# Clustered convolution with channel gate on one core: where GpSimd's chain and table work stands in its step, who sums the tables' totals, and in which steps bands are scaled

## Chip, core and metric

One Trainium2 chip, one core. The metric is the device time of one execution in microseconds (us), lower is better. Engines: TensorE (PE in the profile), VectorE (DVE), ScalarE (ACT), GpSimd (POOL), SyncE (SP, which issues all DMAs here).

## What is computed

x is 8 images of 256 channels and 128x128 pixels. Layer 0 adds a clustering convolution of the group-normalised x; layer 1 adds a channel gate.

```python
y = einsum('nchw,dc->ndhw', gn(x), Wp) + bp           # 8 heads x (32 point + 32 value) channels
# each image: 4 regions of 64x64; each region and head: 64 centres, means of 8x8 pixels
sim = sigmoid(alpha * cos(x_point, c_point) + beta)
max_v, max_i = sim.max(axis=2), sim.argmax(axis=2)    # best centre of every pixel
agg = cat_c.at[idx].add(mv * cat_x)                   # weighted sums per centre, and their count
agg = agg[:, :-1] / agg[:, -1:]                       # the table of a region
disp = mv * agg[idx]                                  # every pixel gathers its centre's row
x = x + einsum('nchw,dc->ndhw', disp, Wm) + bm
# layer 1: s = sigmoid(w2 @ relu(w1 @ mean(diagonal DCT of gn(x)))) per channel
x = x + gn(x) * s
```

## The kernel before

The work is one stream of 512 groups G (8 images x 4 regions x 16 groups of 4 rows x 64 columns, PER = 64 groups an image, GROUPS = 16 a region), run as a software pipeline: every engine has its own loop over steps i, and in step i each does another stage of another group. The order in each loop is written out by hand, and engines wait for each other by semaphores that count groups. An engine takes its instructions in order, so what it waits for holds up all behind.

- TensorE, step i: small matmuls of the two chains (below) where they fall in this step; the similarities with the centres for G2 = i-2 (bank<-ch,yh and so on); the projection of G1 = i-1 (bank<-xh,wph first), which needs GpSimd's xl; the gather for J1 = i-21 (L1244, bank<-tab,hot_t), which needs the region's table `tab` when J1 begins a region; the values of G2; the mixing of J2 = i-22; the transposes of what was gathered (L1275); the weighted sums into bank 5 (L1289), which need GpSimd's vpart; the norms (L1302), which need ScalarE's ysq and VectorE's yl.
- GpSimd, step i: vpart of G3 = i-3 (L676); the scaling of one band of finished rows if one is due (`fin`, L682); chain, table and centre work if due; xl of G0 = i (L722), the low part of x; vals of G2 (L729), which needs ScalarE's first vpart; dl of J1 (L736), which needs ScalarE's copies of the gathered rows.
- fp32 products are made of three passes with a high and a low part, which is why xl, dl, yl and vpart exist.

A region's table is made 3 to 5 steps after its last group was projected. TensorE closes the sums in step 18 + 16R (R counts regions; they read the groups up to i-3). In step 19 + 16R ScalarE copied the totals from PSUM (`hold_totals`, L816), GpSimd added their three parts, made the count `den` (`table_mean`, L591 to L596), VectorE inverted it (L1069), and GpSimd multiplied, added the bias and wrote the table's first of three bf16 parts (L599, L601, L581, L585). In step 20 + 16R GpSimd wrote the other two (`table_rest`, L581, L585, L581) and told of it with s_tab. In step 21 + 16R TensorE's gather reads them. Modulo 16 these are steps 3, 4 and 5. `centres_low` for the next region, four subtractions, is in step 9 (mod 16).

Two chains of short operations pass between the engines once an image, one link a step, by two lists: `fold_at` (for image n: channel sums, group variance and reciprocal root, weights scaled by ScalarE in `fold_weights`, bias, centres and their normalising) and `gate_at` (sums of the finished image, variance, the two small layers, scale and offset). Both tell each engine what to do at link 0, 1, 2, ... Finished rows go to DRAM (`mixed`), and are loaded back as 32 bands an image when its gate is known, scaled by GpSimd and stored, two buffers (`fin`); `scale_at` says in which steps. The last image's bands are held in memory (`hold_band`) and scaled at the very end by ScalarE and VectorE. SyncE's order in a step: transposes of the one-hot rows, loads of x, store of mixed rows, the load of a band, loads of chunks for the next image's channel sums, holds, the store of a band.

Of the kernel before, what the change touches and what calls it, by code (L numbers as in the profile page):

```python
# [8 lines left out]
ALU = mybir.AluOpType  # L9
# [30 lines left out]
def cluster_block(nc, x, wp_t, bp_col, bv_diag, wm_t, bm_col, alpha, beta, w1_t, w2_t, first_centre, out):  # L40
# [19 lines left out]
    STEPS = NG + ADD + 9  # L60
# [27 lines left out]
    def fold_at(i):  # L88

        return [(n, i - (PER * n - 16)) for n in range(1, N) if 0 <= i - (PER * n - 16) < 16]  # L90

    def gate_at(i):

        start = [PER * n + PER + ADD - 1 + (n == N - 1) for n in range(N)]
        return [(n, i - start[n]) for n in range(N) if 0 <= i - start[n] < 7]

    SCALE0 = PER + ADD + 8

    def scale_at(i):

        return [(n, (i - PER * n - SCALE0) // 2) for n in range(N - 1)
                if 0 <= i - PER * n - SCALE0 < 2 * BANDS and (i - PER * n - SCALE0) % 2 == 0]

    ctx = ExitStack()
    with ctx:
# [51 lines left out]
        held = crs[:, 0:KT * AGG].rearrange("p (k q c) -> p k q c", k=KT, q=PARTS)  # L157
# [180 lines left out]
        fold_links, gate_links = (2, 6, 7, 8, 9), (2, 4, 5)  # L338
# [15 lines left out]
        def _(sp):  # L354
# [90 lines left out]
            for i in range(STEPS):  # L445
# [6 lines left out]
                for n, b in scale_at(i + 2):  # L452
                    load_band(n * BANDS + b, n, b, n * BANDS + b - 2)
# [5 lines left out]
                for n, b in scale_at(i - 1):  # L459
                    u = n * BANDS + b  # L460
                    sp.wait_ge(s_scaled, upto(u))
                    store_band(u, n, b, [fin[:, u % 2, f] for f in range(2)])

# [14 lines left out]
        def _(pool):  # L478
# [109 lines left out]
            def table_mean(R):  # L588
                n, r = R // 4, R % 4
                pool.wait_ge(s_tread, upto(R))  # L590
                pool.tensor_tensor(total, held[:, :, 0], held[:, :, 1], ALU.add)  # L591
                pool.drain()
                pool.tensor_tensor(total, total, held[:, :, 2], ALU.add)
                pool.drain()
                pool.tensor_scalar(den[:, :, :], total[:, :, CH:CH + 1], 1.0, None, ALU.add).then_inc(s_den, 1)
                pool.tensor_tensor(aggf[:, :, :], total[:, :, 0:CH], cvd[:, n % 2, r], ALU.add)  # L596
                pool.drain()
# [74 lines left out]
            for i in range(STEPS):  # L672
# [12 lines left out]
                for n, link in fold_at(i):  # L685
                    if link == 0:
                        pooled_blocks(n)
                    if link == 2:
                        read("fold", n, 0)
                        variance(gst1, var1, tm1, s_var)  # L690
                    if link == 4:
                        group_rstd(n)
                    if link == 6:
                        kept_bias(n)
                    if link == 7:
                        squared_centres(n)
                    if link in (11, 12, 13):
                        normalised(n, link - 11)
                    if link == 15:
                        centres_low(4 * n)  # L700
                for n, link in gate_at(i):
                    if link == 1:
                        image_sums(n)
                    if link == 2:
                        read("gate", n, 0)
                        variance(gst2, var2, tm2, s_gvar)
                    if link == 3:
                        gate_input(n)
                    if link == 6:
                        gate_scale(n)  # L710
                R = (i - 19) // GROUPS
                if (i - 19) % GROUPS == 0 and 0 <= R < 4 * N:
                    table_mean(R)
                R = (i - 20) // GROUPS
                if (i - 20) % GROUPS == 0 and 0 <= R < 4 * N:
                    table_rest(R)
                R = (i - 1 + CENTRE_LEAD) // GROUPS
                if (i - 1 + CENTRE_LEAD) % GROUPS == 0 and R < 4 * N and R % 4:
                    centres_low(R)
# [10 lines left out]
                if on(J1):  # L730
                    pool.wait_ge(s_dh, upto(J1))
                    pool.wait_ge(s_o, upto(before(J1)))
                    if J1 == late + 1:
# [3 lines left out]
                                       ALU.subtract).then_inc(s_dl, 1)  # L737


        @block.scalar  # L740
        def _(act):
# [72 lines left out]
            def hold_totals(R):  # L814
                act.wait_ge(s_agg, upto(R * GROUPS + GROUPS - 1))
                nc.scalar.activation(held.rearrange("p k q c -> p (k q c)"),  # L816
                                     a_ps.rearrange("p k c -> p (k c)"), ACT.Copy, scale=keep_s).then_inc(s_tread, 1)

# [20 lines left out]
            for i in range(STEPS):  # L839
# [19 lines left out]
                R = (i - 19) // GROUPS  # L859
                if (i - 19) % GROUPS == 0 and 0 <= R < 4 * N:  # L860
                    hold_totals(R)
# [28 lines left out]
                for n, link in fold_at(i):  # L890
# [6 lines left out]
                    if link == 7:  # L897
                        centres(n)
                    if link == 8:
                        centre_values(n)  # L900
                    if link == 10:
                        centre_norms(n)
                    if link == 14:
                        centres_high(4 * n)
                for n, link in gate_at(i):
                    if link == 5:
# [30 lines left out]
                for n, link in gate_at(i):  # L937
                    if link == 2:
# [18 lines left out]
        def _(dve):  # L957
# [40 lines left out]

            def region_statistics(n, r):
# [15 lines left out]
            for i in range(STEPS):  # L1015
# [33 lines left out]
                for n, link in fold_at(i):  # L1049
# [3 lines left out]
                    if link == 6:  # L1053
                        projected("fold", n, 1)
                        folded_bias(n)
                    if link == 9:
                        projected("fold", n, 4)
                        centre_squares(n)
                for n, link in gate_at(i):
                    if link == 2:  # L1060
                        projected("gate", n, 0)
                        V.tensor_copy(gst2.rearrange("p k e -> p (k e)"), f_ps[:, 0:4]).then_inc(s_fr, 1)
                    if link == 4:
# [280 lines left out]
```

## Time and profile before

| | before |
|---|---|
| median of 3 runs | 4753.57 us (4753.42 to 4755.43) |
| profiled execution | 4749.32 us |
| its span, first to last instruction | 4747.4 us |
| TensorE busy | 4436.3 us, 93% |
| VectorE, ScalarE, GpSimd busy | 76%, 70%, 68% |
| mean granted clock of TensorE | 0.98 |

The profile is of one execution. The span is the time from its first instruction to its last. A group's row gives its line in the kernel, the engine, the operation, what it writes and reads, how often it ran, busy time and mean duration. In rows in order of time the first number is the start, the second the duration of the row's instructions from first to last, and in brackets stands how long the engine had been idle and what ended that. Matmuls are pipelined, so their rows overlap.

### The profile page before, as it was taken

How to read it: one execution, taken by the hardware profiler on the slowest of the kernel's cores; microseconds unless marked ns; L12 is line 12 of the kernel's file. 1: busy time of each engine (PE TensorE's matmuls, PEld its weight loads, DVE VectorE, ACT ScalarE, POOL GpSimd, SP SyncE). 2: the span in 40 equal slices, each digit the busy share in tenths (PEclk: the TensorE clock that was granted, in tenths of full speed). 3: DMA queues.
4: the chain of work that ended last, by engine and by line, in shares of the span. 5: the costliest groups of instructions: out<-in, count | busy, mean ns of one | idle time of the engine just before them, and what ended most of it. 6: DMA issues, size and time to landing. Idle time of an engine off the chain costs nothing.

```text
span 4747.4 us, 141619 instructions
## 1 busy us (share of the span) xinstructions
PE 4436.3 (93%) x51792; PEld 4259.2 (90%) x51792; DVE 3599.6 (76%) x7894; ACT 3326.7 (70%) x8843; POOL 3219.1 (68%) x3519
## 2 busy tenths in 40 slices
PE   2888999999999999999999999999999999999992
PEld 2788999999999999999999999999999999999982
DVE  5766778887887878887788878887788777777763
ACT  5766677777777777777777767777777776666652
POOL 2555666676777777777777767777777777777762
PEclk8999999999999999999999999999999999999996
DMA  5544455586877778777777767777678776666668
GB/s 182 126 100 110 113 121 129 136 189 165 186 189 186 181 169 189 184 189 178 174 189 181 190 164 182 190 186 187 162 187 191 186 167 145 155 150 156 155 153 261
DMA packets 1823073, 798.83 MB, mean 168 GB/s; under 512 B 1629216, under 2 KB 1629616, under 8 KB 1822384
## 3 DMA queue, kind: packets, MB, share of 16 engines
q1 hardware_dynamic: 1822384, 789.77, 68.7%
q8 instruction: 417, 6.83, 0.6%
q14 instruction: 272, 2.23, 0.2%
HBM read 395.15 MB, written 260.05 MB: 138 GB/s over the span
## 4 chain that ended last, share of the span: by engine, by line
PE 70%; POOL 13%; issue 6%; POOLq 4%; ACT 3%; DMA 2%; SPq 1%; DVE 1%; ACTq 0%; DVEq 0%
PE bank L1136 48%; PE bank L1302 8%; PE bank L1244 6%; PE bank L1289 4%; POOL xl L722 3%; PE bank L1275 3%; POOL vals L729 2%; POOL dl L736 2%; POOL vpart L676 2%; POOL fin L682 2%; DMA out<-fin 1%; DMA chunk<-x 1%; ACT xh L874 1%; ACT ysq L865 1%; POOLq L579 0%
## 5 line engine op out<-in xcount | busy, mean ns | idle before, releaser
L722 POOL TENSOR_TENSOR xl<-xr,xh 128x512 fp32r<-128x512 f32 x512 | 654.7, 1279 | 584.4 <-ACT xh L874 569.9
L729 POOL TENSOR_TENSOR vals<-vals,vpart 128x528 f32<-128x528 f32 x512 | 614.8, 1201 | 519.2 <-ACT vpart L915 519.1
L1036 DVE TENSOR_TENSOR gath<-bank,mv 128x512 f32<-128x512 f32 x503 | 347.9, 692 | 622.9 <-PE bank L1244 622.0
L1021 DVE TENSOR_REDUCE rank<-bank 128x8 f32<-128x512 f32 x1024 | 694.8, 690 | 94.4 <-PE bank L1136 81.5
L849 ACT ACTIVATE yh<-bank,bpf 128x256 fp32r<-128x256 f32 x1024 | 428.4, 469 | 364.6 <-PE bank L1136 363.7
L1136 PE MATMUL bank<-xh,wph 128*128 128x256 f32 x2048 | 583.8, 285 | 92.7 <-POOL xl L722 58.8
L1046 DVE TENSOR_TENSOR hot<-bank,rank 128x512 bf16<-128x512 f32 x1024 | 655.6, 682 | 0.0
L676 POOL TENSOR_TENSOR vpart<-vals,vpart 128x528 bf16<-128x528 f32 x512 | 611.6, 1194 | 64.6 <-ACT vpart L843 64.5
L736 POOL TENSOR_TENSOR dl<-dsq,dh 128x512 fp32r<-128x512 f32 x503 | 649.6, 1291 | 6.6 <-ACT dsq L917 6.4
L889 ACT ACTIVATE dh<-bank 128x512 fp32r<-128x512 f32 x503 | 299.8, 596 | 481.8 <-PE bank L1275 481.5
L1136 PE MATMUL bank<-ch,yh 128*128 128x256 f32 x2048 | 620.9, 303 | 0.0
L1136 PE MATMUL bank<-wph,xh 128*128 128x256 f32 x2048 | 612.0, 299 | 0.0
L1136 PE MATMUL bank<-dh,wmh 128*128 128x256 f32 x2012 | 571.4, 284 | 11.1 <-POOL dl L736 11.1
L1136 PE MATMUL bank<-cl,yh 128*128 128x256 f32 x2048 | 574.2, 280 | 0.0
L1136 PE MATMUL bank<-xl,wph 128*128 128x256 f32 x2048 | 573.9, 280 | 0.0
L1136 PE MATMUL bank<-xh,wpl 128*128 128x256 f32 x2048 | 573.7, 280 | 0.0
L1136 PE MATMUL bank<-ch,yl 128*128 128x256 f32 x2048 | 572.5, 280 | 0.0
L1136 PE MATMUL bank<-dh,wml 128*128 128x256 f32 x2012 | 570.8, 284 | 0.0
L1136 PE MATMUL bank<-dl,wmh 128*128 128x256 f32 x2012 | 570.4, 283 | 0.0
L1136 PE MATMUL bank<-wpl,xh 128*128 128x256 f32 x2048 | 569.7, 278 | 0.0
L1136 PE MATMUL bank<-wph,xl 128*128 128x256 f32 x2048 | 569.5, 278 | 0.0
L1302 PE MATMUL bank<-hsum,ysq 128*128 128x4 f32 x4096 | 536.3, 254 | 34.5 <-DVE yl L1077 31.9
(204 smaller groups left out, 13241.6 us busy)
## 6 DMA issues: line engine op xcount, KB each, us to landing
xr<-x SPq DMA_DIRECT2D x1024, 128.0 KB, 2.5
mixed<-xr SPq DMA_DIRECT2D x480, 256.0 KB, 2.6
chunk<-x SPq DMA_DIRECT2D x448, 256.0 KB, 3.9
fin<-mixed SPq DMA_DIRECT2D x448, 256.0 KB, 3.8
out<-fin SPq DMA_DIRECT2D x896, 128.0 KB, 3.4
xr<-x SPq DMA_DIRECT2D x64, 256.0 KB, 6.6
hot_t<-hot SPq DMA_TRANSPOSE x1024, 2.5
out<-hot_t SPq DMA_DIRECT2D x18, 512.0 KB, 6.0
```

The source lines that it names most:

```text
L676: pool.tensor_tensor(vpart[:, 2], vals[:, G3 % 2], vpart[:, 1], ALU.subtract).then_inc(s_v3, 1)
L722: pool.tensor_tensor(xl[:, G0 % 2], xr[:, G0 % SLOTS], xh[:, G0 % 2].bitcast(F32), ALU.subtract).then_inc(s_xl, 1)
L729: pool.tensor_tensor(vals[:, G2 % 2], vals[:, G2 % 2], vpart[:, 0], ALU.subtract).then_inc(s_r1, 1)
L736: pool.tensor_tensor(d_low[:, :, :], d_all[:, :, :], d_high[:, :, :].bitcast(F32), ALU.subtract).then_inc(s_dl, 1)
L849: op = nc.scalar.activation(yh[:, m], y_ps[:, m], ACT.Identity, bias=b[:, m:m + 1])
L889: nc.scalar.activation(d_high[:, :, :], d_bank[:, :].rearrange("p (m f) -> p m f", m=M), ACT.Copy)
L1021: op = V.tensor_reduce(rank[:, t], sims[t], axis=AX.X, op=ALU.max)
L1036: V.tensor_tensor(g_out.rearrange("p (a c) -> p a c", c=CH) if J1 >= late and J1 % 2 else gath[:, :].rearrange("p (a c) -> p a c", c=CH), ...
L1046: V.tensor_tensor(hot[:, G2 % 2, t].rearrange("p (h s) -> p h s", h=HEADS), sims[t], rank[:, t].rearrange("p (h o) -> p h o", o=1).broadca ...
L1136: op = mm(out, a, b, start=i == 0, stop=i == len(passes) - 1)
L1244: op = mm(g_bank[:, c:c + 64], hot_t[:, J1 % HOTS, kt, t * P:(t + 1) * P], tab[:, J1 // GROUPS % 2, part, kt].rearrange("p j c -> p (j c)" ...
L1302: op = mm(n_ps[:, c:c + HPM], ysq[:, m, t * P:(t + 1) * P], hsum[:, :, 0], start=True, stop=True)
```

## The change

GpSimd's chain, table and centre work is issued last in its step, behind dl, where it was issued behind the band and ahead of xl. The three parts of the totals are summed by one VectorE reduction from PSUM (`totals`), which also makes den, adds the centres' values and inverts den; ScalarE's copy and four GpSimd operations go. Several links move by a step: after link 6 the fold's go one later, and the whole fold starts one step earlier, so links up to 6 run a step earlier than before and the later ones in the same step; the gate's take ten steps for seven. Bands are scaled in steps 1, 2, 5, 7, 9, 11, 13, 15 (mod 16) instead of all odd ones, and end two steps later; SyncE loads a band behind the store of another instead of ahead of chunks and holds. The loop has three more steps at its end, 547 for 544.

```diff
--- before.py
+++ after.py
@@ -87,19 +87,21 @@
...
-        return [(n, i - (PER * n - 16)) for n in range(1, N) if 0 <= i - (PER * n - 16) < 16]
+        return [(n, i - (PER * n - 17)) for n in range(1, N) if 0 <= i - (PER * n - 17) < 17]
...
-        return [(n, i - start[n]) for n in range(N) if 0 <= i - start[n] < 7]
-
-    SCALE0 = PER + ADD + 8
+        return [(n, i - start[n]) for n in range(N) if 0 <= i - start[n] < 10]
+
+    SCALE0 = PER + 2 * GROUPS
+    SCALED = (1, 2, 5, 7, 9, 11, 13, 15)
...
-        return [(n, (i - PER * n - SCALE0) // 2) for n in range(N - 1)
-                if 0 <= i - PER * n - SCALE0 < 2 * BANDS and (i - PER * n - SCALE0) % 2 == 0]
+        return [(n, (i - PER * n - SCALE0) // GROUPS * len(SCALED) + SCALED.index((i - PER * n - SCALE0) % GROUPS))
+                for n in range(N - 1) if 0 <= i - PER * n - SCALE0 < 2 * BANDS
+                and (i - PER * n - SCALE0) % GROUPS in SCALED]
...
@@ -449,8 +450,6 @@
...
-                for n, b in scale_at(i + 2):
-                    load_band(n * BANDS + b, n, b, n * BANDS + b - 2)
...
@@ -460,6 +459,8 @@
...
                     store_band(u, n, b, [fin[:, u % 2, f] for f in range(2)])
+                for n, b in scale_at(i + 2):
+                    load_band(n * BANDS + b, n, b, n * BANDS + b - 2)
...
@@ -587,14 +588,6 @@
...
             def table_mean(R):
                 n, r = R // 4, R % 4
-                pool.wait_ge(s_tread, upto(R))
-                pool.tensor_tensor(total, held[:, :, 0], held[:, :, 1], ALU.add)
-                pool.drain()
-                pool.tensor_tensor(total, total, held[:, :, 2], ALU.add)
-                pool.drain()
-                pool.tensor_scalar(den[:, :, :], total[:, :, CH:CH + 1], 1.0, None, ALU.add).then_inc(s_den, 1)
-                pool.tensor_tensor(aggf[:, :, :], total[:, :, 0:CH], cvd[:, n % 2, r], ALU.add)
-                pool.drain()
                 pool.wait_ge(s_rec, upto(R))
...
@@ -682,41 +675,6 @@
                     op.then_inc(s_scaled, 1)
-                for n, link in fold_at(i):
...
-                if (i - 1 + CENTRE_LEAD) % GROUPS == 0 and R < 4 * N and R % 4:
-                    centres_low(R)
                 if on(G0):
@@ -735,6 +693,41 @@
                     _, d_all, d_high, d_low, _ = weighted_set(J1)
                     pool.tensor_tensor(d_low[:, :, :], d_all[:, :, :], d_high[:, :, :].bitcast(F32),
                                        ALU.subtract).then_inc(s_dl, 1)
+                for n, link in fold_at(i):
+                    if link == 0:
+                        pooled_blocks(n)
+                    if link == 2:
+                        read("fold", n, 0)
+                        variance(gst1, var1, tm1, s_var)
+                    if link == 4:
+                        group_rstd(n)
+                    if link == 7:
+                        kept_bias(n)
+                    if link == 8:
+                        squared_centres(n)
+                    if link in (12, 13, 14):
+                        normalised(n, link - 12)
+                    if link == 16:
+                        centres_low(4 * n)
+                for n, link in gate_at(i):
+                    if link == 1:
+                        image_sums(n)
+                    if link == 3:
+                        read("gate", n, 0)
+                        variance(gst2, var2, tm2, s_gvar)
+                    if link == 4:
+                        gate_input(n)
+                    if link == 8:
+                        gate_scale(n)
+                R = (i - 19) // GROUPS
+                if (i - 19) % GROUPS == 0 and 0 <= R < 4 * N:
+                    table_mean(R)
+                R = (i - 20) // GROUPS
+                if (i - 20) % GROUPS == 0 and 0 <= R < 4 * N:
+                    table_rest(R)
+                R = (i - 1 + CENTRE_LEAD) // GROUPS
+                if (i - 1 + CENTRE_LEAD) % GROUPS == 0 and R < 4 * N and R % 4:
+                    centres_low(R)
@@ -810,11 +803,6 @@
...
-            def hold_totals(R):
-                act.wait_ge(s_agg, upto(R * GROUPS + GROUPS - 1))
-                nc.scalar.activation(held.rearrange("p k q c -> p (k q c)"),
-                                     a_ps.rearrange("p k c -> p (k c)"), ACT.Copy, scale=keep_s).then_inc(s_tread, 1)
...
@@ -894,16 +879,16 @@
...
                     if link == 5:
                         fold_weights(n)
-                    if link == 7:
+                    if link == 8:
...
-                    if link == 5:
+                    if link == 7:
                         gate(n)
...
@@ -995,6 +980,22 @@
...
+            def totals(R):
+
+                n, r = R // 4, R % 4
+                dve.wait_ge(s_agg, upto(R * GROUPS + GROUPS - 1))
+                dve.wait_ge(s_tab, upto(R - 1))
+                if n and r == 0:
+                    dve.wait_ge(s_cen, upto(n))
+                V.tensor_reduce(total, a_ps.rearrange("p k (q c) -> p k c q", q=PARTS), axis=AX.X, op=ALU.add
+                                ).then_inc(s_tread, 1)
+                dve.wait_ge(s_tread, upto(R))
+                V.tensor_scalar(den[:, :, :], total[:, :, CH:CH + 1], keep_s, 1.0, ALU.mult, ALU.add
+                                ).then_inc(s_den, 1)
+                V.scalar_tensor_tensor(aggf[:, :, :], total[:, :, 0:CH], keep_s, cvd[:, n % 2, r], ALU.mult, ALU.add)
+                dve.wait_ge(s_den, upto(R))
+                V.reciprocal(den[:, :, :], den[:, :, :]).then_inc(s_rec, 1)
...
@@ -1050,23 +1051,22 @@
...
                 if (i - 19) % GROUPS == 0 and 0 <= R < 4 * N:
-                    dve.wait_ge(s_den, upto(R))
-                    V.reciprocal(den[:, :, :], den[:, :, :]).then_inc(s_rec, 1)
+                    totals(R)
...
```

The order of GpSimd's instructions is the first place, the two steps in which a table is made, 3 and 4 (mod 16), in a region of the third image. L676, L722, L729 and L736 are vpart, xl, vals and dl. Before, from the table's mean in step 3 to xl of step 4:

```order
L599 TENSOR_TENSOR aggf<-aggf,den 128x128
L601 TENSOR_TENSOR aggf<-aggf,bvd 128x128
L581 CAST tab<-aggf 64x4x32 x2
L585 TENSOR_TENSOR aggf<-aggf,tab 64x128 x2
L722 TENSOR_TENSOR xl<-xr,xh 128x512
L729 TENSOR_TENSOR vals<-vals,vpart 128x528
L736 TENSOR_TENSOR dl<-dsq,dh 128x512
L676 TENSOR_TENSOR vpart<-vals,vpart 128x528
L581 CAST tab<-aggf 64x4x32 x2
L585 TENSOR_TENSOR aggf<-aggf,tab 64x128 x2
L581 CAST tab<-aggf 64x4x32 x2
L722 TENSOR_TENSOR xl<-xr,xh 128x512
```

And now, from behind step 3's dl to vpart of step 5 (L592 was L599, L594 L601, L582 L581, L586 L585; L669 is vpart, L680 xl, L687 vals, L694 dl):

```order
L592 TENSOR_TENSOR aggf<-aggf,den 128x128
L594 TENSOR_TENSOR aggf<-aggf,bvd 128x128
L582 CAST tab<-aggf 64x4x32 x2
L586 TENSOR_TENSOR aggf<-aggf,tab 64x128 x2
L669 TENSOR_TENSOR vpart<-vals,vpart 128x528
L680 TENSOR_TENSOR xl<-xr,xh 128x512
L687 TENSOR_TENSOR vals<-vals,vpart 128x528
L694 TENSOR_TENSOR dl<-dsq,dh 128x512
L582 CAST tab<-aggf 64x4x32 x2
L586 TENSOR_TENSOR aggf<-aggf,tab 64x128 x2
L582 CAST tab<-aggf 64x4x32 x2
L669 TENSOR_TENSOR vpart<-vals,vpart 128x528
```

The table's mean moved from ahead of step 3's xl to behind its dl, its rest from ahead of step 4's xl to behind step 4's dl, the last work before step 5. Ahead of the first row there stood before the band (L682) and the four operations L591 to L596, which are gone from this step.

The second place is VectorE in step 3 of the same region. Before:

```order
L1036 TENSOR_TENSOR gath<-bank,mv 128x512
L1046 TENSOR_TENSOR hot<-bank,rank 128x512 x2
L1069 RECIPROCAL den<-den 128x4
L1073 RECIPROCAL mv<-ez 128x16
L1077 SCALAR_TENSOR_TENSOR yl<-bank,bpf,yh 128x256 x2
```

And now:

```order
L1037 TENSOR_TENSOR gath<-bank,mv 128x512
L1047 TENSOR_TENSOR hot<-bank,rank 128x512 x2
L991 TENSOR_REDUCE csq<-bank 128x132
L994 TENSOR_SCALAR den<-csq,cols 128x4
L996 SCALAR_TENSOR_TENSOR aggf<-csq,cols,cvd 128x128
L998 RECIPROCAL den<-den 128x4
L1073 RECIPROCAL mv<-ez 128x16
L1077 SCALAR_TENSOR_TENSOR yl<-bank,bpf,yh 128x256 x2
```

VectorE's one reciprocal (L1069 before, L998 now) has three operations ahead of it, the first of which reads PSUM; all four stand between hot and mv.

## Rows read from the trace of the kernel before

**Rows 1.** The page, part 4: chain that ended last, by engine.
```profile
PE 70%; POOL 13%; issue 6%; POOLq 4%; ACT 3%; DMA 2%; SPq 1%; DVE 1%; ACTq 0%; DVEq 0%
```
**Rows 2.** TensorE in order of time, plain steps: gathers and the sums.
```profile
1364.43 0.87 PE L1244 MATMUL bank<-tab,hot_t 128*128 128x64 bf16 x24
...
1372.79 0.87 PE L1244 MATMUL bank<-tab,hot_t 128*128 128x64 bf16 x24
...
1376.92 0.56 PE L1289 MATMUL bank<-vpart,hot 128*64 128x99 bf16 x16
```
**Rows 3.** GpSimd in order of time, the same step as the gather at 1364.43.
```profile
1367.56 1.28 POOL L722 TENSOR_TENSOR xl<-xr,xh 128x512 fp32r<-128x512 f32 x1 [2.26 <-ACT xh L874]
...
1371.22 1.29 POOL L736 TENSOR_TENSOR dl<-dsq,dh 128x512 fp32r<-128x512 f32 x1
1372.48 1.19 POOL L676 TENSOR_TENSOR vpart<-vals,vpart 128x528 bf16<-128x528 f32 x1
```
**Rows 4.** TensorE in order of time, gathers of steps 3 and 4.
```profile
1389.68 0.87 PE L1244 MATMUL bank<-tab,hot_t 128*128 128x64 bf16 x24
...
1398.27 0.39 PE L1136 MATMUL bank<-xh,wph 128*128 128x256 f32 x1 [1.07 <-POOL xl L722]
...
1399.79 0.87 PE L1244 MATMUL bank<-tab,hot_t 128*128 128x64 bf16 x24
```
**Rows 5.** GpSimd in order of time, steps 3 and 4.
```profile
1394.01 0.40 POOL L599 TENSOR_TENSOR aggf<-aggf,den 128x128 f32<-128x128 f32 x1
...
1395.90 0.91 POOL L585 TENSOR_TENSOR aggf<-aggf,tab 64x128 f32<-64x128 f32 x2
...
1400.57 1.21 POOL L676 TENSOR_TENSOR vpart<-vals,vpart 128x528 bf16<-128x528 f32 x1
...
1403.72 0.62 POOL L581 CAST tab<-aggf 64x128 bf16<-64x128 f32 x2
```
**Rows 6.** VectorE in order of time, step 3.
```profile
1391.20 1.28 DVE L1046 TENSOR_TENSOR hot<-bank,rank 128x512 bf16<-128x512 f32 x2
1393.49 0.18 DVE L1069 RECIPROCAL den<-den 128x4 f32<-128x4 f32 x1 [1.02 <-POOL den L595]
```
**Rows 7.** TensorE in order of time, gathers around two other long steps.
```profile
2002.06 0.87 PE L1244 MATMUL bank<-tab,hot_t 128*128 128x64 bf16 x24
...
2012.56 0.87 PE L1244 MATMUL bank<-tab,hot_t 128*128 128x64 bf16 x24
...
2304.56 0.87 PE L1244 MATMUL bank<-tab,hot_t 128*128 128x64 bf16 x24
...
2313.52 0.87 PE L1244 MATMUL bank<-tab,hot_t 128*128 128x64 bf16 x24
```
**Rows 8.** In order of time, the fold's weights scaled: TensorE's gather, GpSimd's dl.
```profile
1685.25 0.87 PE L1244 MATMUL bank<-tab,hot_t 128*128 128x64 bf16 x24
...
1693.84 1.27 POOL L736 TENSOR_TENSOR dl<-dsq,dh 128x512 fp32r<-128x512 f32 x1
```
**Rows 9.** List of waits, TensorE: us in total, times, longest.
```profile
PE bank L1155 <- ACT ws L784: 12.8, 8, 5.0
```
**Rows 10.** Stretches: length, busy PE, PEld, DVE, ACT, POOL, granted clock, DMA, GB/s.
```profile
303.90:307.30 3.40, 3.40 (x28) 3.31 (x29) 1.79 (x4) 1.65 (x6) 1.19 (x1) 0.52 0.02 5
255.23:259.40 4.17, 1.49 (x13) 1.48 (x13) 2.13 (x5) 1.06 (x3) 1.59 (x2) 1.00 0.37 124
259.40:263.00 3.60, 3.60 (x50) 3.60 (x49) 2.69 (x7) 2.87 (x8) 1.26 (x2) 1.00 0.23 46
1693.00:1696.40 3.40, 3.40 (x15) 3.11 (x14) 0.40 (x1) 1.66 (x6) 3.27 (x3) 0.54 0.80 240
```
**Rows 11.** The tail in order of time: a hold by SyncE, GpSimd's last bands.
```profile
4647.52 2.03 SPq L429 DMA_DIRECT2D hot_t<-mixed  x4
...
4686.94 1.52 POOL L682 TENSOR_SCALAR fin<-fin,small 128x512 f32<-128x512 f32 x2 [0.72 <-DMA fin<-mixed]
4692.50 1.51 POOL L682 TENSOR_SCALAR fin<-fin,small 128x512 f32<-128x512 f32 x2 [4.05 <-DMA fin<-mixed]
```

More of the change, by code:

```diff
@@ L59, in cluster_block @@
     BLOCKS = H // CS
-    STEPS = NG + ADD + 9
+    STEPS = NG + ADD + 12
     xf = x.rearrange("n (k p) h w -> n p k h w", p=P)
@@ L156, in cluster_block @@
         crs = sb("crs", [P, M * 4 * CENTRES])
-        held = crs[:, 0:KT * AGG].rearrange("p (k q c) -> p k q c", k=KT, q=PARTS)
         total = csq[:, K * P:K * P + KT * (CH + 1)].rearrange("p (k c) -> p k c", k=KT)
@@ L336, in cluster_block @@
         block = ctx.enter_context(nc.Block())
-        fold_links, gate_links = (2, 6, 7, 8, 9), (2, 4, 5)
+        fold_links, gate_links = (2, 7, 8, 9, 10), (3, 6, 7)
         order, step_of = {}, {}
@@ L684, in _ @@
                     op.then_inc(s_scaled, 1)
-                for n, link in fold_at(i):
[L686 to L694, printed above, removed]
-                    if link == 7:
[L696 to L717, printed above, removed]
-                if (i - 1 + CENTRE_LEAD) % GROUPS == 0 and R < 4 * N and R % 4:
-                    centres_low(R)
                 if on(G0):
@@ L858, in _ @@
                                          ).then_inc(s_ez, 1)
-                R = (i - 19) // GROUPS
-                if (i - 19) % GROUPS == 0 and 0 <= R < 4 * N:
-                    hold_totals(R)
                 if on(G1):
@@ L896, in _ @@
                         fold_weights(n)
-                    if link == 7:
+                    if link == 8:
                         centres(n)
-                    if link == 8:
+                    if link == 9:
                         centre_values(n)
-                    if link == 10:
+                    if link == 11:
                         centre_norms(n)
-                    if link == 14:
+                    if link == 15:
                         centres_high(4 * n)
                 for n, link in gate_at(i):
-                    if link == 5:
+                    if link == 7:
                         gate(n)
@@ L937, in _ @@
                 for n, link in gate_at(i):
-                    if link == 2:
+                    if link == 3:
                         estimate(s_gvar, n, log2, var2, rstd2, s_grstd)
@@ L1052, in _ @@
                         V.tensor_copy(gst1.rearrange("p k e -> p (k e)"), f_ps[:, 0:4]).then_inc(s_fr, 1)
-                    if link == 6:
+                    if link == 7:
                         projected("fold", n, 1)
                         folded_bias(n)
-                    if link == 9:
+                    if link == 10:
                         projected("fold", n, 4)
@@ L1059, in _ @@
                 for n, link in gate_at(i):
-                    if link == 2:
+                    if link == 3:
                         projected("gate", n, 0)
                         V.tensor_copy(gst2.rearrange("p k e -> p (k e)"), f_ps[:, 0:4]).then_inc(s_fr, 1)
-                    if link == 4:
+                    if link == 6:
                         projected("gate", n, 1)
@@ L1107, in _ @@
                         dve.drain().then_inc(s_gsum, 1)
-                    if link == 5:
+                    if link == 7:
                         dve.wait_ge(s_gexp, upto(n))
```

## Prediction

> **What bounds the kernel now.** I read the page first. Its chain that ended last lies on TensorE for 70% of the span and on GpSimd for 13% [rows 1]: TensorE sets the pace, and GpSimd is what holds it up where it stands. Then I took the order of time on TensorE in a plain stretch. The gathers (L1244), one a step, start 8.36 us apart, with no idle time between [rows 2]. So a step of the steady state is 8.36 us of TensorE, and what the change can move is only what is in excess of it. I count times in a step from the start of its gather, and call steps by their number mod 16.
>
> In that frame GpSimd runs xl at 3.13 to 4.41, dl ends at 8.08, and vpart of the next step begins at once [rows 3]. The deadlines are TensorE's: dl is done 0.28 us before the next gather starts, and vpart's end, 0.88 after that gather, is 3.25 us ahead of the sums that read it (L1289, at 4.13) [rows 2, 3]. xl is read by the projection that stands some 1.5 us ahead of the next gather [rows 4], at about 6.9, so it has 2.5 us to spare.
>
> The table steps are the largest excess. From the gather of step 3 to that of step 4 there are 10.11 us [rows 4], though 8.36 and 0.17 for the extra clearing matmul are TensorE's own: 1.58 us are lost, 1.07 of them as idle time until GpSimd's xl [rows 4], which stood behind the table's chain.
>
> **The change, part by part.** *Tables: the wait that goes.* xl no longer stands behind the table. The mean, now from L599's operation to L585's, took 2.80 us (1394.01 to 1396.81) [rows 5]. At the close of step 3 it begins at about 8.6 (dl a little late, as VectorE is) and ends at 11.4, which is 2.75 in step 4; vpart follows and ends at about 4.0, the sums want it at 4.13. It fits with 0.1 us in hand. VectorE used to wait 1.02 us for GpSimd's den and then take 0.18 for the reciprocal, ending 1.19 us after hot [rows 6]. Now it does the totals itself: 396 elements from PSUM (two compares of 512 take 1.28 [rows 6]; I take 0.56), then three short ones of 0.17, 0.28 and 0.18, 1.2 in all. That is the same moment, so yl, which TensorE reads, is neither earlier nor later; I keep 0.15 us of loss. ScalarE's copy of the totals goes, and has slack anyway. Gain: 31 tables x 1.43 = 44.3 us.
>
> *Tables: the wait that comes.* The rest of the table took from 1401.77 to 1404.34 = 2.57 us [rows 5]. Before, it ran ahead of xl in step 4, and the table was ready nearly four microseconds before its first reader, the gather of step 5 (1399.79 + 8.36). Now it stands behind dl, which ends at 8.08; it ends at 10.65, and the gather of step 5 is due at 8.36. GpSimd can't begin it sooner: dl comes from ScalarE's copies of what TensorE transposed in the same step. So TensorE, which takes its work in order, idles 2.3 us, and with the refilling of its pipeline I take 2.45 us. Behind the gather stand all of TensorE's matmuls of the step; nothing covers this. In 24 of the 31 tables inside the loop: 58.8 us.
>
> In the other seven, one per image, two things fall together: the next image's weights are scaled by ScalarE in step 52 of the image instead of 53, which is the step of the table's rest. Where they ran before, they pushed dl's end to 9.86 us after the gather [rows 8]. In step 52 the table is then ready at 9.86 + 2.57 = 12.4, and TensorE loses 4.2 us up to that gather. (The reciprocal root of the group is in step 51 now, behind the same GpSimd queue as the mean: vpart comes some 1.2 us late for the sums. This is part of the 4.2, not on top, since the gather waits for the absolute time.) 7 x 4.2 = 29.4 us. Together the new waits cost 88.2.
>
> *Other chain work at the close.* Where the gate's input and the centres' low half met, a step took 10.50 us, of which 0.25 are small matmuls: 1.9 lost [rows 7]; with the image sums two steps earlier I take 2 us x 7 = 14. Steps with a part of normalising, or the low half of a new image, lose 0.6 each (2304.56 to 2313.52) [rows 7]: 12 x 0.6 = 7.2. For 14 steps with a lone low half I put half of that, 4; for the group's root 2. TensorE waited 12.8 us for the scaled weights, 8 times [rows 9]; one more step between them ends seven waits of 1.11, with refilling 9. For VectorE's late yl in six tables 2. All these fit in the 3.25 us ahead of the sums, since each is under 3.3 us long. Together 38 us gained.
>
> *Bands.* They leave steps 3 and 4, and so keep vpart's slack free there. Two of them now stand in adjacent steps (1 and 2), and SyncE, which stores a band and then waits for the landing before it loads the next, holds back what is behind it by some 3 us once per 16 steps: the next transposes have about 4 us. I put nothing. In the tail, where SyncE paces the steps, a hold takes 2.03 us [rows 11] and now runs while the store lands: four times, 8 us gained. But one more band stands in front of the gate's last link, and bands come 5.56 us apart there (4686.94 to 4692.50) [rows 11]. Net 2.5 gained. The three added steps cost nothing by themselves.
>
> *Clock.* The matmuls before the fold's, with the 1.11 us wait, leave TensorE at a granted clock of 0.54 over 1693.0 to 1696.4, so mostly the lower level of 1.2 GHz [rows 10]; six images have such a stretch, 1.4 us each. Without the wait I take them as gone: 8.4. The new waits are longer. After one of 3.88 us the clock was 0.52 over 3.4 us [rows 10], which costs about 1.6 us. After one of 2.68 us (255.23 to 257.91) it stayed at 1.00 [rows 10]. So a new wait of 2.4 may do either: the bounds are 0 and 31 x 1.6 = 50. I take 18, in the middle, since the fold shows a fall after a shorter wait and the seven longer ones are near 3.88: 28.8.
>
> Sum: -44.3 + 88.2 - 38 - 2.5 - 8.4 + 28.8 = +23.8 us. The profiled execution took 4749.3, 1.9 more than its span; with the change 4773.1. The median of the runs is 4.3 above the profiled one, so **4777 us**.
>
> **Rivals.**
> *VectorE stands behind GpSimd.* The third operation of the totals reads two tensors of SBUF, and no VectorE operation in the loop before does; so no row prices it beside GpSimd. It would start at 3.4 after the gather, while xl runs 3.13 to 4.41 [rows 3]. If it had to wait for xl's end, yl, and with it TensorE, would be 0.85 late in 31 tables: +26 us, 4803. For it: the totals fall into xl's time in every table. Against it: nothing; the rows show GpSimd's durations steady, but beside VectorE operations of another kind.
> The Trainium skill (SBUF — State Buffer, Who interferes with whom) says that a VectorE instruction with two SBUF inputs and a GpSimd instruction that reads SBUF exclude each other for their whole length, the first to start winning. By that rule the time would be this rival's; no row here shows it.
>
> *The clock holds.* If no wait of 2.4 to 4.2 us brings the clock down, 28.8 go: 4749, no change. The 2.68 us case speaks for it, the 3.88 case against it for the long ones.
>
> *The table fits, and the change is faster.* If the table's rest were ready at the gather, only gains would stand: 4777 - 88 - 29 = 4660. It turns on one moment: dl must end by 8.36 - 2.57 = 5.8 after the gather of step 4, where it ends at 8.08. GpSimd does idle before vals, but waits for ScalarE there, which waits for VectorE and TensorE of the same step, and the change takes nothing from these in step 4. So little speaks for it.
>
> *Queue.* If SyncE's adjacent bands make chunks late for VectorE, 28 places at about 1 us: 4805.
>
> **How the numbers follow.** Forecast 0.53, its own range 4757 to 4800 by the number of clock falls and the tail's 8 us either way; VectorE behind GpSimd 0.18; queue 0.06; the clock holds 0.15; the table fits 0.08. A measurement can tell about 0.2%, 9.5 us, from no change. Slower by more than that: 0.47 of the forecast, 0.18 and 0.06, together 0.71; within: 0.06 of the forecast and 0.10 of the clock's case; faster: its other 0.05, and the 0.08. The range, with both ends of the clock's cost and VectorE's case: 4743 to 4806.
>
> **What would show it.** Right: the list of waits has TensorE L1244 waiting for GpSimd's tab some 31 times, about 2.3 us each, the longest near 4; the 1.07 waits for xl are gone; the gathers of steps 4 and 5 lie about 10.8 apart, those of steps 3 and 4 8.7. Stretches of granted clock near 0.5 behind some of these waits. VectorE's third operation of the totals begins with the second's end, or (rival) with xl's. Wrong: no TensorE wait for tab, or waits under 1 us.

## The result and the profile after

The changed kernel takes 4795.56 us (median of 4 runs, 4792.79 to 4804.2) against 4753.49 before (4751.91 to 4755.43): ratio 1.0091, 95% interval 1.0074 to 1.0109. It is slower by 42 us, inside the range given and on the side forecast, but 18.6 us above the predicted 4777. The profiled execution took 4794.37, 45.1 more than the one of before, where the sum said 23.8.

Head of the page, busy time by engine, and the chain that ended last, of the changed kernel:

```profile
span 4792.4 us, 141491 instructions
...
PE 4439.1 (93%) x51792; PEld 4272.5 (89%) x51792; DVE 3654.8 (76%) x7990; ACT 3310.0 (69%) x8811; POOL 3176.6 (66%) x3391
...
PE 80%; POOL 4%; issue 3%; DVE 3%; POOLq 3%; DMA 2%; ACT 2%; SPq 2%; ACTq 0%; DVEq 0%
```

Against [rows 1], GpSimd left the chain (13% to 4%), TensorE has 80% of it, and yet the time is longer: the chain says who held the end at each moment, not how long the road is. The list of TensorE's waits (us in total, times, longest) is what tells:

```profile
PE bank L1244 <- POOL tab L582: 82.8, 32, 7.3
...
PE bank L1302 <- DVE yl L1077: 53.0, 51, 2.7
...
PE bank L1136 <- POOL xl L680: 13.4, 1, 13.4
...
PE bank L1289 <- POOL vpart L669: 8.0, 8, 1.4
PE bank L1155 <- ACT ws L777: 5.0, 1, 5.0
```

The same three waits in the kernel before:

```profile
PE bank L1136 <- POOL xl L722: 58.8, 49, 13.4
...
PE bank L1302 <- DVE yl L1077: 31.9, 27, 2.7
...
PE bank L1244 <- POOL tab L581: 4.8, 1, 4.8
```

31 of the 32 waits for tab are the forecast ones; the longest is that of the last table, in the tail, where the kernel before had its one. The waits for xl are gone from the loop but for the first, and of those for the scaled weights [rows 9] one is left. The line for yl was not forecast. TensorE's norms wait for VectorE's yl 24 times more than before, and 30 of the 51 waits are now in step 3, nearly all of 0.89 us.

The table's two steps in order of time. TensorE:

```profile
1406.49 0.87 PE L1244 MATMUL bank<-tab,hot_t 128*128 128x64 bf16 x24
...
1412.24 1.03 PE L1302 MATMUL bank<-hsum,ysq 128*128 128x4 f32 x8 [0.89 <-DVE yl L1077]
...
1417.57 0.87 PE L1244 MATMUL bank<-tab,hot_t 128*128 128x64 bf16 x24
...
1428.70 0.86 PE L1244 MATMUL bank<-tab,hot_t 128*128 128x64 bf16 x24 [2.62 <-POOL tab L582]
```

VectorE in step 3:

```profile
1408.01 1.28 DVE L1047 TENSOR_TENSOR hot<-bank,rank 128x512 bf16<-128x512 f32 x2
1409.20 0.56 DVE L991 TENSOR_REDUCE csq<-bank 128x132 f32<-128x396 f32 x1
1409.80 1.11 DVE L994 TENSOR_SCALAR den<-csq,cols 128x4 f32<-128x4 f32 x1
1410.83 0.34 DVE L996 SCALAR_TENSOR_TENSOR aggf<-csq,cols,cvd 128x128 f32<-128x128 f32 x1
1411.09 0.17 DVE L998 RECIPROCAL den<-den 128x4 f32<-128x4 f32 x1
```

GpSimd in the same two steps:

```profile
1409.62 1.27 POOL L680 TENSOR_TENSOR xl<-xr,xh 128x512 fp32r<-128x512 f32 x1 [2.11 <-ACT xh L859]
...
1423.54 1.21 POOL L687 TENSOR_TENSOR vals<-vals,vpart 128x528 f32<-128x528 f32 x1 [1.57 <-ACT vpart L900]
1424.70 1.30 POOL L694 TENSOR_TENSOR dl<-dsq,dh 128x512 fp32r<-128x512 f32 x1
...
1427.94 0.62 POOL L582 CAST tab<-aggf 64x128 bf16<-64x128 f32 x2
```

Step 4 is as worked out: dl, then the rest of the table, then 2.62 us of waiting and 11.13 us from gather to gather. (This table is among the longer ones; in most plain tables the wait is 2.2 to 2.3 us and the step 10.8.) Step 3, which was to fall from 10.11 to 8.7 us, takes 11.08. L994 works on four elements a partition and takes 1.11 us. It begins 0.18 us after xl has begun on GpSimd and ends with it (1410.91 and 1410.89).

What follows the yl wait is slow too. Two stretches (length, busy PE, PEld, DVE, ACT, POOL, granted clock, DMA, GB/s), one behind that wait in step 3, one in step 4:

```profile
1413.00:1418.00 5.00, 5.00 (x42) 4.96 (x42) 3.08 (x8) 2.81 (x9) 4.04 (x7) 0.66 1.07 280
1423.00:1427.00 4.00, 3.08 (x27) 2.88 (x26) 2.39 (x6) 3.49 (x11) 3.12 (x5) 1.00 0.60 172
```

The granted clock is 0.66 over 5 us, so for a part of them the lower level of 1.2 GHz. A step 3 without such a fall takes 9.5 us, one with it 11.1.

Step lengths, each from one start of the values' first matmul (bank<-wph,xh, right behind the gather) to the next, summed by kind over both traces. The fold's weights fall in step 52 of an image, which is a step 4; image 8 has no fold, so one of the seven there is a plain table:

| steps | before | after | difference |
|---|---|---|---|
| step 3, 28 of images 2 to 8 | 285.5 | 282.5 | -3.0 |
| step 4, 21 without the fold | 175.5 | 227.6 | +52.1 |
| step 52 of an image, 7, six of them with the fold's weights | 61.0 | 89.0 | +27.9 |
| the step behind those, 7 | 84.9 | 75.0 | -9.9 |
| gate chain, 49 | 434.0 | 419.9 | -14.1 |
| step 9 (low half), 21 | 180.1 | 175.6 | -4.5 |
| last steps of an image, 55 | 465.6 | 458.5 | -7.1 |
| all others | | | +1.5 |
| image 1 | 584.4 | 588.4 | +4.0 |
| behind the start of the last group's values | 166.3 | 164.2 | -2.1 |

This makes +44.8, and the spans differ by 45.0.

### The profile page after: what moved, and what is told of

Its sections match the earlier page's. It is cut to its first block, busy times and chain, and to the rows that moved or that the text cites. A ratio compares the mean times of both kernels' runs of the same rounds, so it can differ in the third digit from the quotient of the medians.

```text
span 4792.4 us, 141491 instructions
## 1 busy us (share of the span) xinstructions
PE 4439.1 (93%) x51792; PEld 4272.5 (89%) x51792; DVE 3654.8 (76%) x7990; ACT 3310.0 (69%) x8811; POOL 3176.6 (66%) x3391
## 4 chain that ended last, share of the span: by engine, by line
PE 80%; POOL 4%; issue 3%; DVE 3%; POOLq 3%; DMA 2%; ACT 2%; SPq 2%; ACTq 0%; DVEq 0%
PE bank L1136 54%; PE bank L1302 9%; PE bank L1244 7%; PE bank L1289 4%; PE bank L1275 4%; POOLq L580 1%; POOL xl L680 1%; POOL vals L687 1%; DVE hot L1047 1%; DMA chunk<-x 1%; POOL vpart L669 1%; DMA out<-fin 1%; DVE yl L1077 1%; POOL tab L582 1%; DVE den L994 1%
## 5 line engine op out<-in xcount | busy, mean ns | idle before, releaser
L680 POOL TENSOR_TENSOR xl<-xr,xh 128x512 fp32r<-128x512 f32 x512 | 654.6, 1278 | 635.6 <-ACT xh L859 635.4
L687 POOL TENSOR_TENSOR vals<-vals,vpart 128x528 f32<-128x528 f32 x512 | 615.4, 1202 | 661.6 <-ACT vpart L900 661.1
L669 POOL TENSOR_TENSOR vpart<-vals,vpart 128x528 bf16<-128x528 f32 x512 | 611.6, 1194 | 74.4 <-ACT vpart L831 58.5
L694 POOL TENSOR_TENSOR dl<-dsq,dh 128x512 fp32r<-128x512 f32 x503 | 650.3, 1293 | 9.3 <-ACT dsq L902 9.3
L1302 PEld LDWEIGHTS bank<-hsum,ysq 128*128 128x128 f32 x4096 | 498.9, 191 | 89.9 <-issue 59.1
```

The source lines that it names most:

```text
L669: pool.tensor_tensor(vpart[:, 2], vals[:, G3 % 2], vpart[:, 1], ALU.subtract).then_inc(s_v3, 1)
L680: pool.tensor_tensor(xl[:, G0 % 2], xr[:, G0 % SLOTS], xh[:, G0 % 2].bitcast(F32), ALU.subtract).then_inc(s_xl, 1)
L687: pool.tensor_tensor(vals[:, G2 % 2], vals[:, G2 % 2], vpart[:, 0], ALU.subtract).then_inc(s_r1, 1)
L694: pool.tensor_tensor(d_low[:, :, :], d_all[:, :, :], d_high[:, :, :].bitcast(F32), ALU.subtract).then_inc(s_dl, 1)
L1302: op = mm(n_ps[:, c:c + HPM], ysq[:, m, t * P:(t + 1) * P], hsum[:, :, 0], start=True, stop=True)
```

## Experiments

Theories: **A**, the place of the table's rest, behind dl, costs TensorE some 2.5 us a table. **B**, GpSimd has too much work in that step, wherever the rest stands. **C**, a second loss stands in step 3: VectorE's count is held until GpSimd's xl ends. **D**, the count is slow in itself. The kernel before took 4753.48 us beside the first four experiments (13 runs) and 4755.99 beside the last three (7 runs). The changed kernel itself was not run again beside them.

**1. The table's rest between xl and vals.**

```diff
                         weights_low((i - half) // PER, half)
+                R = (i - 20) // GROUPS
+                if (i - 20) % GROUPS == 0 and 0 <= R < 4 * N:
+                    table_rest(R)
                 if on(G2):
                     pool.wait_ge(s_v1, upto(G2))
...
-                R = (i - 20) // GROUPS
-                if (i - 20) % GROUPS == 0 and 0 <= R < 4 * N:
-                    table_rest(R)
```

> The changed kernel with one thing moved: the table's rest stands between GpSimd's xl and vals of its step, no longer behind dl. Theory A (TensorE's wait for tab comes from the place of the table's rest alone): the 32 waits of 82.8 us in all at the gather go, with 2.4 us of step length each, dl is up to 2.2 us later in that step but is wanted only 2.2 us after the next gather, so nothing takes their place; 4795 - 31 x 2.4 - 3 = about 4718 us, 4705 to 4735. Rival B (GpSimd's work in that step is too much wherever it stands): TensorE waits for dl or vpart instead, and the time stays over 4770.

Measured: 4705.4 us (4698.01 to 4710.39, 4 runs), ratio to before 0.9895 (0.9881 to 0.991). That is at the low end of the range expected, 13 us below the number. The wait for tab has one entry left in the list, that of the last table, in the tail:

```profile
PE bank L1145 <- ACT usum L766: 65.5, 8, 63.3
PE bank L1302 <- DVE yl L1077: 52.9, 50, 2.7
...
PE bank L1244 <- POOL tab L582: 5.8, 1, 5.8
```

GpSimd in step 4:

```profile
1403.07 1.28 POOL L680 TENSOR_TENSOR xl<-xr,xh 128x512 fp32r<-128x512 f32 x1 [0.65 <-ACT xh L859]
1404.50 0.62 POOL L582 CAST tab<-aggf 64x128 bf16<-64x128 f32 x2
1405.26 0.91 POOL L586 TENSOR_TENSOR aggf<-aggf,tab 64x128 f32<-64x128 f32 x2
1406.30 0.62 POOL L582 CAST tab<-aggf 64x128 bf16<-64x128 f32 x2
1407.07 1.20 POOL L690 TENSOR_TENSOR vals<-vals,vpart 128x528 f32<-128x528 f32 x1 [0.16 <-issue]
1408.23 1.28 POOL L697 TENSOR_TENSOR dl<-dsq,dh 128x512 fp32r<-128x512 f32 x1
```

The rest fills time in which GpSimd had waited for vals' input (1.57 us at this place in the changed kernel), and the next gather, at 1408.29, doesn't wait. Moving three lines took 90 us off the changed kernel, more than the 80 of the two rows of the table above. Theory A is shown, and B is wrong: no wait for dl or vpart took the place of the one for tab (4.6 and 9.7 us, where the changed kernel has 4.8 and 8.0). The wait for yl is untouched (52.9 us), so what is behind it is a loss of its own.

**2. The table's rest ahead of xl**, where the kernel before had it; the mean stays at the close.

> The changed kernel with the table's rest ahead of xl, where it stood before the change; the mean stays at the close. Theory A: the wait for tab goes here too, but xl stands behind the mean's end (2.75 us after the gather), vpart 1.2 and the rest 2.6, and ends at 7.8 to 7.9 where it is wanted at 6.9: a new wait of 1 us for xl in 31 steps, so 30 us slower than the kernel with the rest between xl and vals, about 4745. Rival B: over 4770 as well.

Measured: 4726.75 us (4723.66 to 4732.71, 4 runs), ratio 0.9944 (0.9927 to 0.996). Step 4 now loses 0.9 us, since mean and rest both stand ahead of xl:

```profile
1406.62 0.39 PE L1136 MATMUL bank<-xh,wph 128*128 128x256 f32 x1 [0.88 <-POOL xl L683]
```

The order of the three places is as expected (between, ahead, behind), this one 18 us better than its number: the wait for xl stands in 20 tables and not in 31.

**3. VectorE's count, sum and reciprocal behind its multiplication of the values**, so behind yl; the reduction stays. The table's rest stays where the change put it.

```diff
+            def counts(R):
+                n, r = R // 4, R % 4
                 dve.wait_ge(s_tread, upto(R))
                 V.tensor_scalar(den[:, :, :], total[:, :, CH:CH + 1], keep_s, 1.0, ALU.mult, ALU.add
...
                                         [P, TILES * HEADS, CH]), ALU.mult).then_inc(s_vs, 1)
+                R = (i - 19) // GROUPS
+                if (i - 19) % GROUPS == 0 and 0 <= R < 4 * N:
+                    counts(R)
```

> The changed kernel with VectorE's three short operations of the totals (count, sum, reciprocal) behind its vals multiplication; the reduction stays where it is. Theory C (the count, a tensor_scalar from SBUF to SBUF, took 1.06 us on average because it waits for the end of GpSimd's xl): it now starts at about xl's end and takes under 0.35 us; yl is no longer late, TensorE's 51 waits for yl of 53 us fall to some 25 us; 31 x 1.0 = 31 us less and some clock falls less: 4745 to 4768. Rival D (the operation itself is slow, 1.1 us wherever it stands): its mean stays at 1.06 us; TensorE's waits for yl go all the same, with rnorm later instead.

Measured: 4761.14 us (4756.2 to 4765.14, 10 runs), ratio 1.0015 (1.0006 to 1.0024). Step 3 fell from 282.5 us to 239.6 for 28, so 8.56 each: TensorE's own length. VectorE's groups there (busy us, mean ns, idle before):

```profile
L991 DVE TENSOR_REDUCE csq<-bank 128x132 f32<-128x396 f32 x32 | 17.9, 559 | 0.0
L999 DVE SCALAR_TENSOR_TENSOR aggf<-csq,cols,cvd 128x128 f32<-128x128 f32 x32 | 11.0, 343 | 0.0
L997 DVE TENSOR_SCALAR den<-csq,cols 128x4 f32<-128x4 f32 x32 | 7.2, 226 | 0.0
```

In the changed kernel the count's group is

```profile
L994 DVE TENSOR_SCALAR den<-csq,cols 128x4 f32<-128x4 f32 x32 | 33.9, 1059 | 1.1
```

The same operation takes 226 ns between xl and vals and 1059 when it falls into xl, so D is wrong. Theory C is shown: 34.4 us in all, inside the range expected. The hold is not on every operation of VectorE. In experiment 3 the reciprocal of mv (SBUF to SBUF, one input) and yl (one input from PSUM, one from SBUF) stand beside xl in the count's place, and take what they take in other steps:

```profile
1401.67 0.24 DVE L1076 RECIPROCAL mv<-ez 128x16 f32<-128x16 f32 x1
1401.83 0.78 DVE L1080 SCALAR_TENSOR_TENSOR yl<-bank,bpf,yh 128x256 fp32r<-128x256 f32 x2
...
1401.60 1.28 POOL L680 TENSOR_TENSOR xl<-xr,xh 128x512 fp32r<-128x512 f32 x1 [2.21 <-ACT xh L859]
```
Step 3 gave back 42.9 in 28 tables, 25 of it the wait of 0.89 and the rest the clock falls behind it; 6.6 were lost again in the steps behind the plain tables, where the clock now falls behind seven of the waits for tab and not two.

**4. Both.** Edits 1 and 3 together.

> Both moves: the rest between xl and vals, the three short operations behind vals. Theories A and C together: 4718 - 31 = 4687, with fewer clock falls 4665 to 4695, which is faster than the kernel before the change by over 1%. If B or D hold: over 4740.

Measured: 4652.84 us (4650.43 to 4658.42, 4 runs), ratio 0.9788 (0.9773 to 0.9802). That is 143 us off the changed kernel, where 90 and 34 add to 125, and 12 us below the range expected. The sum missed the clock: over the loop, 540 to 4500 us, the trace has 2 stretches of slow matmuls, against 12 with edit 1 alone, 14 with edit 3 alone and 19 in the changed kernel. In the four profiled executions both edits together save 14 us more than the two savings added, and steps 4 and 5, where the waits for tab and the falls behind them were, account for as much. The other 4 us between the medians are not traced.

**5. The sum ahead of the count.** If the hold is on the operation that comes while xl runs, whichever it is, the other one must show it.

```diff
-                V.tensor_scalar(den[:, :, :], total[:, :, CH:CH + 1], keep_s, 1.0, ALU.mult, ALU.add
-                                ).then_inc(s_den, 1)
                 V.scalar_tensor_tensor(aggf[:, :, :], total[:, :, 0:CH], keep_s, cvd[:, n % 2, r], ALU.mult, ALU.add)
+                V.tensor_scalar(den[:, :, :], total[:, :, CH:CH + 1], keep_s, 1.0, ALU.mult, ALU.add
+                                ).then_inc(s_den, 1)
```

> The changed kernel with the first two short operations of the totals swapped: the sum (scalar_tensor_tensor, two SBUF inputs) first, the count (tensor_scalar) second. Theory C1 (both kinds wait for GpSimd): the sum takes about 1.1 us, to xl's end, the count 0.2. C2 (only the tensor_scalar waits): the sum takes 0.34 as before and the count about 0.8, again to xl's end. D (the count is slow in itself): sum 0.34, count 1.1, and yl 0.1 later than in the changed kernel. The time is 4795 within 10 in C1 and C2.

Measured, one run: 4816.47 us, 4759.95 for before beside it. VectorE's groups:

```profile
L994 DVE SCALAR_TENSOR_TENSOR aggf<-csq,cols,cvd 128x128 f32<-128x128 f32 x32 | 37.9, 1186 | 1.1
...
L995 DVE TENSOR_SCALAR den<-csq,cols 128x4 f32<-128x4 f32 x32 | 7.0, 218 | 0.0
```

The roles changed: the sum went from 341 to 1186 ns, the count from 1059 to 218. So both operations are held by GpSimd's xl, and the one that comes first pays. The time was expected within 10 us of the changed kernel's and was 21 above it, or about 14 more if each is taken against the kernel before in its own series; with one run no more can be said. In the traces step 3 grew by 18 us: the sum takes 0.13 longer than the count did, TensorE waits 1.03 in place of 0.89, and its clock fell behind that wait in 20 tables where it had in 10.

**6. GpSimd's order of before, all else changed.** The whole chain block stands ahead of xl again; VectorE keeps the totals, links and bands stay.

> The changed kernel with GpSimd's whole chain block (fold, gate, table's mean and rest, centres' low halves) back ahead of xl, as in the kernel before; the totals stay on VectorE, the links and bands where the change put them. Theory A, the order alone made the kernel slower in the table's steps and faster in the gate's and normalising steps: the 57 us that the kernel with the rest ahead of xl had over the changed one come back (4th and 5th steps), the 26 us of gate, normalising and low halves are lost again, and step 3 changes its wait for yl (0.9 us) for one for xl (1.1 us): 4795.6 - 57 + 26 = 4764 us (4752 to 4778). By the theory that the totals on VectorE are themselves the larger part of the loss, it would stay at 4785 or more.

Measured: 4703.5 us (4698.22 to 4708.03, 4 runs), ratio 0.9891 (0.9876 to 0.9905). The expectation was 60 us off. It took step 4's loss from experiment 2, where the mean stood in it as well; with the mean ahead of step 3's xl, step 4 takes 8.36 us, as before the change. Steps 4 and 5 gave back 91.5 us in the traces where 57 were expected. The rest is in step 3, 9 us shorter and not longer, and in the gate's, last and low-half steps, which lost 19 us and not 26. The mean in step 3 (GpSimd):

```profile
1387.53 0.40 POOL L592 TENSOR_TENSOR aggf<-aggf,den 128x128 f32<-128x128 f32 x1 [3.05 <-DVE den L998]
...
1390.47 1.27 POOL L715 TENSOR_TENSOR xl<-xr,xh 128x512 fp32r<-128x512 f32 x1
```

VectorE's group in this kernel, its code word for word that of the changed one:

```profile
L994 DVE TENSOR_SCALAR den<-csq,cols 128x4 f32<-128x4 f32 x32 | 7.3, 229 | 1.1
```

With xl behind the mean, GpSimd idles while VectorE counts, and the count takes 229 ns. This is the cleanest test of the hold: one kernel, one VectorE program, another order on GpSimd. It also shows what each part is worth. Totals on VectorE, later links and other bands with the old order make the kernel before faster by 52 us; the new order took that and 42 more.

**7. Bands and SyncE's order of before, all else changed.**

> The changed kernel with the bands' steps and SyncE's order of load and store as in the kernel before, all else changed. The theory that the bands are worth nothing in the loop and 2.5 us in the tail: 4798 us (4793 to 4803). The theory that a band ahead of xl in a table's step makes xl late again: one table in two gains some 1.3 us on TensorE for 14 to 28 tables, 4815 to 4835.

Measured: 4808.45 us (4807.6 to 4813.2, 4 runs), ratio 1.0111 (1.0094 to 1.0128), 13 us slower than the changed kernel (10 if each is taken against the kernel before in its own series); neither range was met. The waits on TensorE hardly differ (tab 87.7 us for 82.8, yl 53.8 for 53.0; for dl 10.0 for 4.8). The clock falls do: from 560 us to 4620 the trace has 29 stretches of slow matmuls, against 19 of the changed kernel, worth 0.7 to 1.6 us each. So bands in steps 3 and 4 go with more falls. By what path they bring them is not shown.

**8. All chain work but the table's mean between xl and vals**, with edit 3.

> The best version so far (table's rest between xl and vals, counts behind VectorE's multiplication) with all other chain work but the table's mean also between xl and vals. If GpSimd's idle time ahead of vals takes each of these pieces as it took the table's rest: of what was still lost over 8.36 us a step, 7.4 us in the fold's step and 14 us in the gate's and low halves' steps go, 4652.8 - 20 = 4633 us (4625 to 4650). If the longer pieces push vals and dl behind their deadlines: 0.5 us or more in each of some 110 steps, no better than 4653 and up to 4710.

Measured: 4649.81 us (4646.18 to 4650.79, 4 runs), ratio 0.9777 (0.9762 to 0.9791), the fastest kernel here. It is inside the range expected only at its upper end, 17 us above the number. Its runs overlap those of experiment 4 at the edge (4650.43 to 4658.42), so 3 us between the medians is little more than a trend. In the traces the fold's step gained 7.4 us (65.9 to 58.5 for 7), the step behind it 1.7 and the gate's steps 1.3. Chain by engine:

```profile
PE 91%; DMA 2%; ACT 1%; SPq 1%; issue 1%; DVE 1%; POOL 1%; POOLq 0%; ACTq 0%; DVEq 0%
```

From 700 us to 4480, TensorE is busy 3777.86 of 3780 us:

```profile
700.00:4480.00 3780.00, 3777.86 (x44942) 3645.80 (x44941) 3073.31 (x6817) 2788.86 (x7443) 2760.04 (x2942) 1.00 0.76 177
```

## Why the prediction was right, and where it was off

- *Tables, the wait that comes* (88.2 us): right. 24 plain tables at 2.45 were forecast; 21 of them, in images 2 to 8, cost 52.1, so 2.48 each. The fold's seven were to cost 4.2 each; the row of seven in the table above grew by 27.9, and without the plain table in it (2.4) six cost 25.5, so 4.25 each. Experiment 1 takes the term away.
- *Tables, the wait that goes* (-44.3): this step failed. The xl wait did go, but step 3 gained 3.0 us in 28 tables, not 40. The step said that the totals take 1.2 us, "that is the same moment", with 0.15 of loss. The reduction took 0.56 as said; the three others were put at 0.17, 0.28 and 0.18 and take 0.23, 0.34 and 0.17 where nothing holds them. The count took 1.11 because GpSimd's xl was running. That makes TensorE wait 0.89: step 3 is 9.5 us and not 8.7, 22 us in 28 tables, and the clock falls behind this wait make the other 15.
- *The rival "VectorE stands behind GpSimd"*: it was no rival but true beside the forecast, at nearly its price (+26 us for 31 tables). Its place was wrong by one operation. It let the third operation, which reads two tensors of SBUF, be held; the second was, which reads one and a column. The sum came free behind it at xl's end and took 0.34. The Trainium skill (SBUF — State Buffer, Who interferes with whom) names `tensor_scalar` too among the operations that can take the ports shared with GpSimd, if its operands meet some conditions, not just those with two inputs in SBUF; the trace agrees for both (1059 ns held and 229 free, 1186 and 343). That the ports are the reason is the skill's; the runs show the hold, not what makes it. Treating the rule as an alternative at 0.18 rather than as a term was the misjudgement: "it would start at 3.4 after the gather, while xl runs 3.13 to 4.41" was already known.
- *Clock* (+28.8 and -8.4): about the right total, by luck, for the wrong reason. 18 of the 31 new tab waits were to bring the clock down; nine did. From 540 to 4500 us the trace has 19 falls, against 6 before. Ten are behind the 0.89 us wait for yl, which the forecast did not have, and 2 behind waits of 2.23 for tab in plain tables. The other seven are at the fold's waits for tab, of 2.8 to 4.1 us (at four of them the clock fell while TensorE still waited), so the fold's old falls were replaced rather than gone: the step behind the fold's gained 9.9 us here and 15.8 in experiment 1.
- *Other chain work* (-38): right where it can be read. Gate -14.1 for 14; last steps of an image -7.1 for 7.2; low halves in step 9 -4.5 for 4. The waits for the scaled weights went from 12.8 us to 5.0; their step's -9.9 is no test of the 9, as the clock's old and new falls are in it. Of the 2 for the root and the 2 for VectorE nothing can be read off.
- *Tail and bands* (-2.5 and 0): the tail gained 2.1. The bands' zero in the loop was wrong: by experiment 7 their new steps are worth 10 to 13 us.
- *Queue* and *the table fits*: no sign of the first; dl ended when it had (8.08 us after the gather in most tables), so the second was out.

Together: the 22 us that VectorE's hold cost in 28 tables are about the 21 us by which the sum was short. The other differences, of a few us each and of both signs, about cancel, which is luck.

## What to carry to other kernels

An engine's idle time has a place in the step. Work that was taken from ahead of one deadline should go into the gap in front of a wait (here between xl and vals), not behind the last piece that a deadline needs. Before a short operation is moved to VectorE, see what GpSimd runs at that moment: a short operation that reads SBUF may take as long as GpSimd's long one, as the count and the sum did (the reciprocal of mv did not), and a few places further down it is nearly free. Where a change bundles several edits, test them apart: here all but GpSimd's new order was worth 52 us, and that order cost 92.

## What the hardware showed that was not expected

- A VectorE operation of four elements a partition, SBUF to SBUF, lasts to the end of the GpSimd operation that began 0.18 us earlier: 1.11 us instead of 0.23. 30 of the 32 counts began while xl ran and took 1.11 us on average; the two that did not took 0.23. GpSimd's xl was not longer by it (mean 1278 ns in the changed kernel, and 1279 in experiment 6, where nothing is held).
- The clock follows no single figure such as the length of a wait. In the changed kernel it fell behind 10 of the 0.89 us waits for yl and behind 2 of the plain tab waits of 2.1 to 2.6. In experiment 6, TensorE's waits for xl in step 3 (0.82 us at the place shown) brought no fall from 540 to 4480 us, and those of the kernel before (1.07 us, [rows 4]) none either. What differs in the matmuls behind the two waits was not tried apart.
- Losses through the clock don't add: edits 1 and 3 alone left 12 and 14 of 19 falls, both together 2.

Here is the wait of experiment 6 that brought none, TensorE in order of time:

```profile
1391.79 0.39 PE L1136 MATMUL bank<-xh,wph 128*128 128x256 f32 x1 [0.82 <-POOL xl L715]
```
